# Moving prologue arithmetic to GpSimd and weight preparation to earlier steps in a language-model tower kernel

### What does this kernel compute?

```python
emb = gene_emb[gene_ids] + leaky(h) @ W2 + b2 + pos_emb          # h from expr_values
h = layernorm(emb) * gamma + beta
v = layernorm(h) @ Wv.T
rotors = exp(1j * t * freqs)
h = h + real(cumsum(v * rotors) * conj(rotors)) @ Wo.T
x = act_qdq(layernorm(h))                                        # 16 bit, one scale for the whole tensor
up, gate = act_qdq(x @ dq(w_up).T), act_qdq(x @ dq(w_gate).T)    # dq: blocks of 32, 4 bit
h = h + act_qdq(act_qdq(gate * sigmoid(gate)) * up) @ dq(w_down).T
```

### Which lines change?

Five things move. (1) The second half of the position table (add b2, two subtractions) goes from VectorE to GpSimd, between the gathers of chunk 0 and chunk 1. (2) In `prepare` ScalarE takes -MAGIC off the turns before, not after, it issues the loads of `erow`. (3) `hid` of chunk 1 is computed inside step 2, behind the layer norm of chunk 0, where it was made before the sine and cosine. (4) The block scales follow the block maxima in step 2 instead of step 3. (5) In the draining steps the up weights are quantised in steps 34 and 35 (stage c of chunks 30 and 31), and the weights' halves and their turning are brought forward; nothing of it is left behind the last activation scale. The order in which the four halves use the spare PSUM tensor changes to match.

```diff
--- before.py
+++ after.py
@@ -192,7 +192,7 @@
         cleared, ident_ready, iota_ready = sem("cleared"), sem("ident_ready"), sem("iota_ready")
         dve_step, spec_done, cast_done = sem("dve_step"), sem("spec_done"), sem("cast_done")
         rows_out, parts_out = sem("rows_out"), sem("parts_out")
-        pad_zero = sem("pad_zero")
+        late_half, pad_zero = sem("late_half"), sem("pad_zero")
         mark = {}
         block = ctx.enter_context(nc.Block())
 
@@ -241,9 +241,8 @@
                 if i < PARTS - 1:
                     link(dve.tensor_tensor(wrow[:, :], wrow[:, :], wpart[:, i, :], ALU.subtract))
             dve.wait_ge(place_in, 32)
-            for half in range(2):
-                link(dve.tensor_tensor(place[:, half, :, :], place[:, half, :, :],
-                                       b2[:, :].unsqueeze(1).to_broadcast([P, TPC, H]), ALU.add), f"place{half}")
+            link(dve.tensor_tensor(place[:, 0, :, :], place[:, 0, :, :],
+                                   b2[:, :].unsqueeze(1).to_broadcast([P, TPC, H]), ALU.add), "place")
             dve.wait_ge(spec_done, 2)
             link(dve.tensor_copy(grow[:, :], psG[0:NCOL, 0:H]))
             for i in range(PARTS):
@@ -252,10 +251,9 @@
                     link(dve.tensor_tensor(grow[:, :], grow[:, :], gpart[:, i, :], ALU.subtract))
             mark["parts"] = count[0]
             for j in range(PARTS - 1):
-                for half in range(2):
-                    dve.wait_ge(cast_done, 2 * j + half + 1)
-                    link(dve.tensor_tensor(place[:, half, :, :], place[:, half, :, :],
-                                           w.pos[:, j, half * TPC:(half + 1) * TPC, :], ALU.subtract), f"rest{half}{j}")
+                dve.wait_ge(cast_done, 2 * j + 1)
+                link(dve.tensor_tensor(place[:, 0, :, :], place[:, 0, :, :], w.pos[:, j, 0:TPC, :], ALU.subtract),
+                     f"rest{j}")
             for h in range(KH):
                 link(dve.scalar_tensor_tensor(out=w.wv[:, h, :], in0=psG[:, H:2 * H], scalar=-1.0 / H,
                                               in1=w.wv[:, h, :], op0=ALU.mult, op1=ALU.add))
@@ -307,6 +305,14 @@
                                    pattern=[[-1, P]], channel_multiplier=1).then_inc(ident_ready, 1)
             pool.memset(w.rows[:, :, :], 0.0).then_inc(pad_zero, 1)
             gather(pool, io, w, 0)
+            pool.wait_ge(place_in, 32)
+            pool.tensor_tensor(place[:, 1, :, :], place[:, 1, :, :], b2[:, :].unsqueeze(1).to_broadcast([P, TPC, H]),
+                               ALU.add).then_inc(late_half, 1)
+            for j in range(PARTS - 1):
+                pool.wait_ge(late_half, j + 1)
+                pool.wait_ge(cast_done, 2 * j + 2)
+                pool.tensor_tensor(place[:, 1, :, :], place[:, 1, :, :], w.pos[:, j, TPC:2 * TPC, :], ALU.subtract)\
+                    .then_inc(late_half, 1)
             gather(pool, io, w, 1)
 
         @block.scalar
@@ -326,12 +332,17 @@
                .then_inc(w.turns_ready, 1)
 
             def cast(j, half):
-                act.wait_ge(dve_step, mark[f"place{half}" if j == 0 else f"rest{half}{j - 1}"])
+                if half == 0:
+                    act.wait_ge(dve_step, mark["place" if j == 0 else f"rest{j - 1}"])
+                else:
+                    act.wait_ge(late_half, j + 1)
                 act.activation(w.pos[:, j, half * TPC:(half + 1) * TPC, :], place[:, half, :, :], ACT.Copy)\
                    .then_inc(cast_done, 1)
 
             cast(0, 0)
             cast(0, 1)
+            act.wait_ge(w.turns_ready, KH + 1)
+            act.activation(w.turns[:, :, :], w.turns[:, :, :], ACT.Copy, bias=-MAGIC).then_inc(w.turns_ready, 1)
             act.wait_ge(dve_step, mark["parts"])
             for j in range(PARTS):
                 last = VROWS - PARTS + j + 1
@@ -339,8 +350,6 @@
             for j in range(1, PARTS):
                 for half in range(2):
                     cast(j, half)
-            act.wait_ge(w.turns_ready, KH + 1)
-            act.activation(w.turns[:, :, :], w.turns[:, :, :], ACT.Copy, bias=-MAGIC).then_inc(w.turns_ready, 1)
 
         @block.tensor
         def _(pe):
@@ -393,7 +402,7 @@
             return isinstance(x.c, int) and x.c == c
 
         def piece(m, part, q):
-            return 4 * m + 2 * part + q
+            return 4 * part + 2 * m + q
 
         angles_done, tables_done, wtop_done, wall_done = (
             sem(x) for x in ("angles_done", "tables_done", "wtop_done", "wall_done"))
@@ -504,14 +513,18 @@
                 if d:
                     act.wait_ge(ln_ffn.total_done, TPC * (d.c + 1))
                     squared(ln_ffn, d, 0, h1[:, d.s2, :, :], ln_ffn.total, H, 1)
+                if d and is_chunk(d, NC - 3):
+                    first_half(1)
                 if s:
                     act.wait_ge(ln_emb.total_done, TPC * (s.c + 1))
                     wait(act, centred_done, TPC * s.c)
                     act.activation(ln_emb.mean[:, :], ln_emb.total[:, :], ACT.Copy, scale=-1.0 / H)\
                        .then_inc(ln_emb.mean_done, 1)
                     squared(ln_emb, s, 1, emb, ln_emb.total, H, 0)
-                if a and not is_chunk(a, 1):
-                    relu(a)
+                if a:
+                    act.wait_ge(pre_done, a.c + 1)
+                    wait(act, emb_done, a.c - 1)
+                    act.activation(hid[:, a.s2, :], bank[0][:, :], ACT.Relu, scale=1.0 - SLOPE * SLOPE).then_inc(hid_done, 1)
                 if b and is_chunk(b, NC - 1):
                     first_half(0)
                 if b:
@@ -522,9 +535,7 @@
                     wait(act, x2_turned, KH * d.c)
                     normalise(ln_ffn, d, x2, h1[:, d.s2, :, :])
                 if d and is_chunk(d, NC - 2):
-                    out_of_spare(0, 1)
-                if d and is_chunk(d, NC - 1):
-                    first_half(1)
+                    out_of_spare(1, 1)
                 if b:
                     wait(act, x1_turned, KH * b.c)
                     act.wait_ge(ln_attn.inv_done, b.c + 1)
@@ -548,11 +559,6 @@
                         act.activation(h0[:, s.s4, i, :], centred[:, i, :], ACT.Copy, scale=ln_emb.inv[:, i:i + 1])\
                            .then_inc(ln_emb.out_done, 1)
 
-            def relu(a):
-                act.wait_ge(pre_done, a.c + 1)
-                wait(act, emb_done, a.c - 1)
-                act.activation(hid[:, a.s2, :], bank[0][:, :], ACT.Relu, scale=1.0 - SLOPE * SLOPE).then_inc(hid_done, 1)
-
             def first_half(m):
                 act.wait_ge(wq_done, 4 * (m + 1))
                 act.activation(whalf[m][:, 0, :], w.wnat[m].rearrange("p b i -> p (b i)"), ACT.Copy,
@@ -566,7 +572,6 @@
 
             def aside(s):
                 if s == 1:
-                    relu(Chunk(1, 0, 1, 1))
                     act.wait_ge(angles_done, 4)
                     act.activation(w.sin[:, :, :], w.angle[:, :, :], ACT.Sin).then_inc(tables_done, 1)
                     act.wait_ge(angles_done, 5)
@@ -574,9 +579,8 @@
                                    bias=w.eps[:, 2:3]).then_inc(tables_done, 1)
                 if s == NC + 3:
                     out_of_spare(0, 0)
-                if s == NC + 5:
                     out_of_spare(1, 0)
-                    out_of_spare(1, 1)
+                    out_of_spare(0, 1)
 
             run_steps(act, step, OFFSETS, UNROLL, FIRST, LAST, aside)
 
@@ -597,7 +601,7 @@
                                            w.wo[:, h, :], start=(h == 0), stop=(h == KH - 1))
                     mm.then_inc(out_done, 1)
                 if r and is_chunk(r, NC - 1):
-                    turn_weights(0, 1)
+                    turn_weights(1, 1)
                 if a:
                     pe.wait_ge(hid_done, a.c + 1)
                     wait(pe, ln_emb.total_done, TPC * a.c)
@@ -655,13 +659,12 @@
                 if s == NC + 3:
                     pe.wait_ge(ln_emb.total_done, TPC * NC)
                     turn_weights(0, 0)
-                if s == NC + 5:
                     turn_weights(1, 0)
+                    turn_weights(0, 1)
 
             run_steps(pe, step, OFFSETS, UNROLL, FIRST, LAST, aside)
             pe.wait_ge(largest_done, 1)
             factors.reduce(pe)
-            turn_weights(1, 1)
 
         @block.vector
         def _(dve):
@@ -704,12 +707,16 @@
                     wait(dve, centred_done, TPC * s.c)
                     for i in range(TPC):
                         summed(ln_emb, emb, ps_emb, gene[:, s.s2, :, :], i)
-                if d and is_chunk(d, NC - 1):
-                    quantise(1, 2)
                 if e:
                     dve.wait_ge(x2t_done, KH * (e.c + 1))
                     dve.tensor_reduce(chunk_max[:, bass.ds(e.c, 1)], x2t[:, e.s2, :, :].rearrange("p h t -> p (h t)"), AX_X, ALU.max,
                                       apply_absolute_value=True).then_inc(max_done, 1)
```

(18 more changed lines are left out.)

### Where does the old version spend its time?

How to read it: one execution, slowest core, us unless ns; L and a number is a source line. 1 busy time by engine, 2 the same in 40 slices (tenths; PEclk the granted TensorE clock), 3 DMA queues, 4 the chain that set the end, 5 groups by cost and what they waited for, 6 DMA issues and landing times. The chain is left out here.

```text
span 1693.6 us, 26388 instructions
## 1 busy us (share of the span) xinstructions
PE 1488.4 (88%) x8153; PEld 894.4 (53%) x8182; DVE 1369.8 (81%) x2123; ACT 1029.8 (61%) x1922; POOL 504.2 (30%) x332
## 2 busy tenths in 40 slices
PE   3699999999986799999999999887777883999998
PEld 1466666666665344444444444333333332888887
DVE  7899999999997777777777777799999996554444
ACT  5589999999996432222222222699999993333332
POOL 2588888888874000000000000122222331000000
PEclk9899999999998799999999999999999996999999
DMA  4023223233222233333333333488888743478886
GB/s 155 28 103 115 102 99 110 107 114 107 103 92 99 100 128 132 137 148 124 124 149 136 124 136 148 175 300 301 302 300 300 258 149 119 135 267 304 323 315 236
DMA packets 100441, 283.87 MB, mean 168 GB/s; under 512 B 18207, under 2 KB 36134, under 8 KB 100262
## 3 DMA queue, kind: packets, MB, share of 16 engines
q1 hardware_dynamic: 76462, 247.98, 40.7%
q0 software_dynamic: 6144, 16.79, 3.3%
q10 hardware_dynamic: 17784, 18.49, 3.2%
HBM read 143.90 MB, written 139.30 MB: 167 GB/s over the span
## 5 line engine op out<-in xcount | busy, mean ns | idle before, releaser
L902 PE MATMUL unit_ps<-x_parts,ffn 128*128 (+1 forms) x1152 | 438.5, 381 | 67.4 <-ACT hd_gate L1211 63.5
L903 PE MATMUL unit_ps<-x_parts,ffn 128*128 (+1 forms) x1152 | 437.5, 380 | 0.0
L904 PE MATMUL unit_ps<-x_parts,ffn 128*128 (+1 forms) x1152 | 437.4, 380 | 0.0
L1242 POOL TENSOR_SCALAR hd_sigq<-hd_sig 128x1024 uint16<-128x1024 f32 x96 | 100.3, 1044 | 768.6 <-ACT hd_sig L1215 546.0
L978 ACT ACTIVATE gu_up<-unit_ps 128x1024 f32<-128x1024 f32 x96 | 98.3, 1024 | 358.2 <-PE unit_ps L904 358.2
L902 PEld LDWEIGHTS unit_ps<-x_parts,ffn 128*128 128x128 f16 x1152 | 112.7, 98 | 238.3 <-ACT hd_gate L1211 84.0
L1381 PE MATMUL dn_ps<-down_weights,dn_hi 128*128 128x256 f16 x768 | 210.9, 275 | 13.0 <-DVE dn_lo L1396 12.8
L1382 PE MATMUL dn_ps<-down_weights,dn_hi 128*128 128x256 f16 x768 | 210.7, 274 | 0.0
L1383 PE MATMUL dn_ps<-down_weights,dn_lo 128*128 128x256 f16 x768 | 210.7, 274 | 0.0
L1359 ACT ACTIVATE dn_int<-x_parts,factor 128x3072 int16<-128x3072 f32 x32 | 91.3, 2855 | 180.0 <-DMA x_parts<-prod_scratch 61.0
L904 PEld LDWEIGHTS unit_ps<-x_parts,ffn 128*128 128x128 f16 x1152 | 112.9, 98 | 134.3 <-issue 1.1
(11 more groups left out here) (188 smaller groups left out, 2883.1 us busy)
## 6 DMA issues: line engine op xcount, KB each, us to landing
up_scratch<-gu_up SPq DMA_DIRECT2D x96, 512.0 KB, 2.6
prod_scratch<-hd_prod SPq DMA_DIRECT2D x72, 512.0 KB, 3.5
x_parts<-prod_scratch SPq DMA_DIRECT2D x24, 1536.0 KB, 8.9
bridge<-up_scratch SPq DMA_DIRECT2D x64, 512.0 KB, 4.8
h_scratch<-h SPq DMA_DIRECT2D x32, 512.0 KB, 2.6
x2t_scratch<-x2t SPq DMA_DIRECT2D x32, 512.0 KB, 2.7
bridge<-x2t_scratch SPq DMA_DIRECT2D x32, 512.0 KB, 3.9
hd_up_last<-up_scratch SPq DMA_DIRECT2D x32, 512.0 KB, 4.8
```

What stands on the lines that cost most here:

```text
L902: pe.matmul(ps[:, i * CH:(i + 1) * CH], wa, hi, start=(h == 0), stop=False)
L903: pe.matmul(ps[:, i * CH:(i + 1) * CH], wa, lo, start=False, stop=False)
L904: mm = pe.matmul(ps[:, i * CH:(i + 1) * CH], wb, hi, start=False, stop=(h == KH - 1))
```

### How long did it take before?

| | |
|---|---|
| time, median of 3 runs | 1697.24 us (1695.35 to 1701.32) |
| profiled execution, its time | 1695.35 us |
| profiled execution, its span | 1693.6 us |
| TensorE busy | 1488.4 us (88%) |
| VectorE busy | 1369.8 us (81%) |
| ScalarE busy | 1029.8 us (61%) |
| GpSimd busy | 504.2 us (30%) |
| mean granted TensorE clock | 0.978 of full speed |

### What was expected?

No engine's total was taken to decide, but chains of waits where the pipeline fills and drains: 3.5 (prepare) + 2.7 (filling) - 0.9 (draining) = +5.3 us, giving 1702.5 us, range 1698.5 to 1706.5.

### Did it help?

Run time went up by 0.77%.

The changed kernel takes 1711.51 us (median of 6 runs, 1706.67 to 1717.93) against 1697.16 us for the kernel before in the same job: ratio 1.0077, 95% interval 1.0056 to 1.0096, so slower by 13.1 us and clear of noise. The ratio goes by all 15 recorded runs of the changed kernel and not by the two medians, whose quotient would be 1.0085. The profiled execution has a span of 1705.9 us, 12.3 us more than before. TensorE is busy for 1486.8 us, VectorE for 1378.8, ScalarE for 1032.9, GpSimd for 512.7.

The account below looks back on a forecast made before the run.

Parts of the forecast that it names:

- GpSimd leaves prepare last: End of prepare: GpSimd's last subtraction ends near 24.5 us and four more gathers, 1.25 us apart, near 29.4.
- the block starts 3.5 us later: Start of the block after prepare: GpSimd now leaves last, which delays this start by 3.5 us.
- The block scales add 2.7 us: Filling: the scales come ahead of the sums of chunk 1, on the path; their old place was covered by TensorE; +2.7 us.
- The later hid of chunk 1: Filling: hid of chunk 1, computed later, stays hidden behind the block maxima, with no time added.
- The drain gains 0.9 us: Draining: -0.3 us net from earlier quantising and a shorter end, and -0.6 us from the output product; -0.9 in the sum.
- 1.6 us of delay: Draining: VectorE's earlier quantising delays the last chunk by about 1.6 us.
- the shorter tail: Draining: the last piece of weights and one 1.8 us low half leave the end; with the last chunk's delay, -0.3 us net.
- A clock kept up shortens the output product by 0.6 us: Draining: more transposes in TensorE's 6.73 us gap may keep its clock up and shorten the 6.05 us output product; counted -0.6.

### Why the change made the kernel slower, and where the prediction went wrong

The change makes the kernel slower (1711.51 against 1697.16 us, ratio 1.0077, interval 1.0056 to 1.0096), by three delays at the two ends of the attend phase. In the profiled executions they are +6.0 us in prepare, +2.1 us in filling and loop, and +4.9 us in the drain, 13.0 us together at the first operation of gate_up. Each part alone is slower too: the prologue by 0.49%, the block scales by 0.31%, the drain by 0.17%, together 0.97%, just above the upper end of the whole change's interval (0.96%). The largest, and so the main cause, is the prologue, 8.3 us when made alone (5.4 to 11.2): gathers issued last hold every engine out of the next block. Late gathers alone, with no arithmetic moved, cost 6.1 us (3.9 to 8.1).

*GpSimd leaves prepare last (right), and the block starts 3.5 us later (too small).* The prediction put GpSimd's last subtraction near 24.5 us, the end of four more gathers near 29.4, and the next block right there. The subtraction ended at 24.89 and the last gather at 29.76. The block started at 32.15. The step that failed is that the block begins when the last gather's row ends: it begins 2.4 us after it. With nothing but one wait added to the kernel before, which makes the gathers run from 24.30 to 29.00, the block starts at 31.44, again 2.4 us after their end, and the kernel pays for it as said above. In one run with a memset placed behind the last gather, the memset ran at once (28.95) and the block still started at 31.46, so GpSimd wasn't busy. What was still going on shows in the windows of 1 us of the changed kernel, whose columns are the window, its length, busy time and instructions of TensorE, its weight loads, VectorE, ScalarE and GpSimd, the granted clock, the DMA share and GB/s:

```profile
28.00:29.00 1.00, 0.00 (x0) 0.00 (x0) 0.00 (x0) 0.00 (x0) 0.70 (x2) 1.00 0.35 107
29.00:30.00 1.00, 0.00 (x0) 0.00 (x0) 0.00 (x0) 0.00 (x0) 0.76 (x1) 1.00 0.43 131
30.00:31.00 1.00, 0.00 (x0) 0.00 (x0) 0.00 (x0) 0.00 (x0) 0.00 (x0) 1.00 0.41 127
31.00:32.00 1.00, 0.00 (x0) 0.00 (x0) 0.00 (x0) 0.00 (x0) 0.00 (x0) 1.00 0.01 4
```

Data still moves at 127 GB/s for a microsecond after the last row has ended, and the next block starts at 32.15, about a microsecond after it has stopped. In the kernel before no such wait could show: its last gather's row ended at 16.09 and ScalarE was at work until 25.80. The order of these events suggests that leaving the block waits for the landing; a fixed time behind the last gather isn't ruled out, as no run changed what the gathers move. The Trainium skill, Perfetto Trace Analysis, section "DMA Instruction — SWDGE (GPSIMD)", says that such a row ends when the descriptors have been generated, not when the data has moved; the trace agrees, with transfers until 31 us behind a row that ends at 29.76.

*The block scales add 2.7 us (right in the profiles, too small by the times).* They were said to stand on the path ahead of the sums of chunk 1, and their old place to be covered. In three profiles with the scales moved, filling and loop took 475.40, 476.68 and 477.46 us; in seven without, 472.76 to 474.19. The means (476.5 and 473.5) differ by 3.0 us. The timed cost of the scales alone, 5.3 us (3.2 to 7.3), is larger than the forecast, and why stays open: in its profile two groups of matmuls took 2.77 and 4.23 us at the lower clock, behind an idle stretch of 3.14 us, where they took 2.04 and 3.70 before, but the kernel before has such a stretch too, on other matmuls. The later hid of chunk 1 did stay hidden: TensorE had finished with it at 54.4, while VectorE came to the sums at 57.23.

*The drain gains 0.9 us (wrong in sign).* The prediction charged VectorE for the weight operations at the lengths read from the kernel before, 0.96 to 1.8 us, and so 1.6 us of delay, paid back by the shorter tail. The step that failed is this charge. The weight operations brought forward fall on GpSimd's sum and beta, and three of the four long ones took 3.9 us in place of 1.8, and a short one 2.99 in place of 0.96. The product with the sine of chunk 31 came 15.7 us later than before, 7.6 of it made in the drain, against the 1.6 charged. The savings came: the last output product took 5.16 us in place of 6.05, and from its end to gate_up it was 14.00 in place of 15.78. The 7.6 us of delay less savings of 0.9 and 1.8 are the 4.9 us of the drain. With GpSimd's work in the last chunks cut to a few columns, the same operations in the same order took 1.75, 0.96, 1.75 and 1.81 us, and chunk 31 came only 1.3 us later than in the old order with the same cut, near the 1.6 charged. The loss was gone: 1691.88 us in the new order against 1693.20 in the old one, a difference within the noise. So the charge holds when GpSimd is quiet, and it was lost to the neighbour. The new order alone, with GpSimd at work, cost 2.9 us by the times (0.7 to 4.9), less than the 4.9 of the profile.

The Trainium skill, SBUF — State Buffer, section "Who interferes with whom", states that VectorE and GpSimd share one pair of ports under an exclusive lock: a VectorE operation with two SBUF inputs contends for it with a GpSimd operation that reads SBUF, and a VectorE operation in a two-port mode contends with GpSimd, where the one that issues first holds the pair for its whole length and the other blocks. The trace agrees: 3.89 us is about the rest of GpSimd's sum and 1.75, and GpSimd's beta in turn grew from 2.37 to 3.87. The rows of the kernel before showed the same: GpSimd's product took 3.38 us beside VectorE's product, and its sum of the same size 2.34. With the operands cut to 128x32 the product still took 1.29 us and the sum 0.25, so the extra microsecond does not grow with GpSimd's own work.

*A clock kept up shortens the output product by 0.6 us (near in size, wrong in its reason).* The prediction hoped that transposes in the gap before the last output product keep TensorE's clock up. They didn't: in the changed kernel the granted clock was 0.50, the lower level of 1.2 GHz, for 554 to 558 us and still for the first 2 us of the product, which had started at that level before as well. It only rose earlier within the product: the third and fourth microsecond of it had a mean clock of 0.76, where they had 0.50 before. That the 0.9 us are close to the 0.6 counted is luck. In the two profiles with GpSimd's work cut, the clock stayed at 1.00 in the new order and the product took 3.69 us, against 6.45 in the old one.

The range (1698.5 to 1706.5) was missed by two terms: 3.5 us forecast and 6.0 measured in prepare, -0.9 forecast and +4.9 measured in the drain. The direction was right.

### What carries over to other kernels?

Gathers that GpSimd issued just before a block ended held all engines for 2.4 us behind the last one's row. So put gathers early in a block, where other work covers them, and read the end of a stage from the first row of the next one, not from the last row of the engine that leaves last. Moving them to the start of the next block took the 2.4 us away, but the times here don't show how much of it the kernel gets back. Before moving an elementwise operation between tensors in SBUF on VectorE, look at GpSimd's rows in the stretch where it will land: here its length was its own plus what was left of GpSimd's operation (3.9 us in place of 1.8), and GpSimd's grew the same way (3.87 in place of 2.37). A stage's total doesn't show either; the cost lies in what the stretch does beside it.

### What was not expected of the hardware?

- The time from the last gather's end to the next block was 2.4 us in three profiles (29.76 to 32.15, 29.75 to 32.19, 29.00 to 31.44), while work that ended with ScalarE was followed by the next block within 0.3 us (25.80 to 26.11).
- A cast of 12x128 on VectorE took 2.94 us where it had taken 0.39, beside GpSimd's operation of 128x1024 (10.84 to 13.19). Its row begins 0.5 us ahead of GpSimd's and ends 0.09 us behind it, so a very small operation can pay for the whole of a large one. It shows again where only the prologue was changed (2.81 us), and with the gathers in the next block it was an operation of 128x4 (1.83 us in place of 0.30) and a cast of 9x256 (2.10 in place of 0.28):

```profile
10.34 2.94 DVE L240 CAST wpart<-wrow 12x128 bf16<-12x128 f32 x1
...
10.84 2.35 POOL L309 TENSOR_TENSOR place<-place,b 128x1024 f32<-128x1024 f32 x1
```

- Gathers were slower beside VectorE's angles as well: in the first microseconds of the block they took 2.00 to 2.72 us each next to operations of 128x2048, and 0.94 to 0.97 at the end of prepare with VectorE idle. The loads of the weights ran beside the first three (up to 449 GB/s), but had stopped for most of the fourth (36.80, 2.72 us), so the loads alone don't explain it.
